# Key-sum reciprocals carried by the block-diagonal context mask, with a new order of turns

**Trace summary.** How to read it: one execution, slowest core, us unless ns; L and a number is a source line. 1 busy time by engine, 2 the same in 40 slices (tenths; PEclk the granted TensorE clock), 3 DMA queues, 4 the chain that set the end, 5 groups by cost and what they waited for, 6 DMA issues and landing times.

```text
span 139.4 us, 3167 instructions; the slowest of 8 cores (135.8 to 139.4 us)
## 1 busy us (share of the span) xinstructions
PE 112.1 (80%) x1268; PEld 87.7 (63%) x1268; DVE 98.3 (70%) x243; ACT 59.8 (43%) x125; POOL 39.6 (28%) x52
## 2 busy tenths in 40 slices
PE   0579986699997899477997899889997999857640
PEld 0577662587874667355784686668885798745430
DVE  0219796879799999856859879865975656244763
ACT  3700002308399665722036538151676353394330
POOL 6100002010109500436245134254022932223320
PEclk9999968689999999955599999999999999999985
DMA  3999999992497000000000000000000001000012
GB/s 91 211 294 278 290 299 248 293 411 110 104 213 138 5 0 0 7 0 0 0 0 0 0 0 2 5 0 0 0 5 5 2 0 38 5 5 0 5 37 76
DMA packets 4878, 11.07 MB, mean 79 GB/s; under 512 B 504, under 2 KB 3448, under 8 KB 4480
## 3 DMA queue, kind: packets, MB, share of 16 engines
q1 hardware_dynamic: 4304, 10.50, 27.2%
q10 hardware_dynamic: 560, 0.38, 1.1%
HBM read 10.33 MB, written 0.55 MB: 78 GB/s over the span
## 4 chain that ended last, share of the span: by engine, by line
PE 46%; issue 20%; DVE 14%; ACT 11%; POOL 5%; DMA 2%; POOLq 0%; DVEq 0%; ACTq 0%
PE bank L525 18%; PE bank L534 8%; PE bank L541 3%; PE bank L658 3%; DMA small<-in_small 2%; PE bank L673 2%; POOL z L365 2%; DVE prob L1028 2%; DVE nmax L1023 2%; ACT vbd L505 2%; PE bank L820 2%; PE bank L548 1%; PE bank L791 1%; DVE tmask L957 1%; PE bank L685 1%
## 5 line engine op out<-in xcount | busy, mean ns | idle before, releaser
L525 PE MATMUL bank<-ht,w 128*128 128x256 f32 x48 | 14.6, 465 | 1.9 <-ACT ht L451 1.1
L320 POOL TENSOR_TENSOR rstd<-mv,neg_half 128x2 f32<-128x2 f32 x8 | 5.6, 702 | 30.6 <-DVE mv L972 25.5
L525 PEld LDWEIGHTS bank<-ht,w 128*128 128x128 f32 x48 | 11.0, 237 | 4.7 <-ACT ht L451 1.5
L534 PE MATMUL bank<-w,ht 128*128 128x256 f32 x48 | 11.4, 383 | 0.8 <-ACT ht L488 0.7
L365 POOL TENSOR_TENSOR z<-z,max 128x320 f32<-128x320 f32 x8 | 5.8, 726 | 19.1 <-DVE max L1174 19.1
L525 PE MATMUL bank<-orow,w 128*128 128x80 f32 (+1 forms) x64 | 11.1, 329 | 0.1
L534 PEld LDWEIGHTS bank<-w,ht 128*128 128x128 f32 x48 | 9.0, 193 | 2.3 <-ACT ht L488 1.1
L525 PEld LDWEIGHTS bank<-orow,w 128*128 128x128 f32 x64 | 9.4, 191 | 1.0 <-ACT orow L491 0.3
L820 PE MATMUL bank<-ident,z 128*128 128x128 f32 x32 | 5.2, 285 | 4.1 <-ACT z L512 4.1
L569 PE MATMUL bank<-small,x 128*128 128x2 f32 x16 | 3.7, 351 | 5.8 <-DMA x<-in_x 5.8
L1170 DVE TENSOR_TENSOR z<-bank,tmask 128x160 f32<-128x160 f32 x16 | 4.4, 317 | 5.1 <-PE bank L807 5.1
(11 more groups left out here) (162 smaller groups left out, 272.1 us busy)
## 6 DMA issues: line engine op xcount, KB each, us to landing
w<-in_w SPq DMA_DIRECT2D x2, 1024.0 KB, 14.9
w<-in_w SPq DMA_DIRECT2D x1, 1792.0 KB, 24.8
sample_rows<-kept SPq DMA_DIRECT2D x2, 768.0 KB, 9.4
rowvec<-in_rowvec SPq DMA_DIRECT2D x1, 902.0 KB, 13.3
adj<-in_adj SPq DMA_DIRECT2D x1, 880.0 KB, 20.9
first_w<-in_first_w SPq DMA_DIRECT2D x1, 768.0 KB, 15.2
first_w<-in_first_w SPq DMA_DIRECT2D x1, 512.0 KB, 7.2
cond_row<-in_cond SPq DMA_DIRECT2D x2, 256.0 KB, 18.3
```

Of the source, the lines that this page charges most:

```text
L320: pool.tensor_tensor(rstd[g][:], mv[g][:, :, 1], neg_half[:], ALU.pow).then_inc(s[name + "_rs", g], 1)
L525: i = pe.matmul(dst[:, mh * n:(mh + 1) * n], W(name, k, mh * P, mh * P + P), rhs(k), start=(k == 0), stop=(k == KC - 1))
L534: i = pe.matmul(dst[:, t * C:(t + 1) * C], src[:, k, t * P:(t + 1) * P], W(name, k), start=(k == 0), stop=(k == KC - 1))
```

**Starting point.**

| | us |
|---|---|
| median of 3 runs (lowest to highest) | 140.32 (139.93 to 140.64) |
| the profiled execution's own time | 141.25 |
| its span on the slowest core, shown here | 139.4 (the 8 cores: 135.8 to 139.4) |
| busy: TensorE / VectorE / ScalarE / GpSimd | 112.1 / 98.3 / 59.8 / 39.6 |
| granted TensorE clock, mean of the span, this core | 0.922 |

**Task.**

```python
# per sample: 64 tokens x 256 channels; 16 heads of 16
x = _L0(x, cond)                       # scales the channels kept by a weighted draw
x = _L1(x, cond, ...)                  # conditioned norm, softmax attention over 64 tokens, norm
def _L2_cond_ref(x, emb, gate_msa, norm_g, norm_b, Wq, bq, Wk, bk, Wv, bv, emb_W, emb_b, sn_g, sn_b, out_W, out_b):
    ...
    xn = layer_norm(x, norm_g, norm_b)
    q = (xn @ Wq + bq).reshape(B, T, H, dh)
    k = (xn @ Wk + bk).reshape(B, T, H, dh)
    v = (xn @ Wv + bv).reshape(B, T, H, dh)
    q = jax.nn.softmax(q, axis=-1)
    k = jax.nn.softmax(k, axis=1)
    ctx = jnp.einsum('bnhd,bnhl->bhdl', k, v)
    y = jnp.einsum('bnhd,bhdl->bnhl', q, ctx).reshape(B, T, D)
    ...
    h = layer_norm(y, sn_g, sn_b) * (1.0 + scale) + shift
    h = jax.nn.silu(h) @ out_W + out_b
    return x + gate_msa * h
x = _L3(x, cond, mask, ...)            # two masked attentions over 20 keys, relu, residual
```

**Change tried.** GpSimd gets two new multiplies per group (`l2_kw0`, `l2_kw1`): each writes the mask times the key-sum reciprocals of one tile into `krec_bd`, an unused part of the buffer `kbd`. VectorE multiplies the context by `krec_bd` and not by the mask, in as many instructions as before. ScalarE copies the turned queries with one unscaled instruction. The four strings of `ORDER` are new from near their beginnings on, in all layers and not only around the changed steps.

```diff
--- before.py
+++ after.py
@@ -42,10 +42,10 @@
 
 
 ORDER = {
-    "act": "pipaa0a010i10i001a1001000111aa011a1i1000000110101101001100001000100a111101111111",
-    "pool": "ii01ii10aa0i000111a0010110010010a0a101110111",
-    "pe": "pqpqpqappqqpqpaqa0a0010011110a0001a00a10010101101111100a00000100110a11011001010010a00010010a1001001111101011111110111",
-    "dve": "ppqpqpqpqpaqa00a011001j0100101a10101000j101a11j10a1001100001000000110011011101110j011001001000111101111110011",
+    "act": "pipiia0ia01a00110101001001101a11010010001010a011010011010001010101a10aa110101111",
+    "pool": "iia001i1a0i0001ia110010010a11010101100011001a111",
+    "pe": "pqppqqappqqpqpaq0a0010a0111100010a1001a10011a0110a10110001001000a010110110010100100101010100101111100010aa11111001111",
+    "dve": "ppqppqqpqpqa0a010a1010a000011111100010011110jj10001a11000001000001001101j101110a1j011011001011100001111100111",
 }
 
 
@@ -61,7 +61,7 @@
     "l1_vectors": "l1_x l1_hv l1_kbd0 l1_kbd1 l1_h1 l1_a l1_x2",
     "l2_vectors": "l2_kmax l2_qb l2_qmax l2_vs l2_ksum l2_krec l2_qsum l2_qrec l2_ctxs0 l2_ctxs1 l2_yr0 l2_yr1 l2_hv l2_s0 l2_s1 l2_og l2_x3",
     "l3_vectors": "l3_nz l3_sf l3_kbd0 l3_kbd1",
-    "pool_sums": "l1_xb l1_hb l2_xb l2_ksub l2_qsub l3_qn l3_qb l3_sfb",
+    "pool_sums": "l1_xb l1_hb l2_xb l2_ksub l2_qsub l2_kw0 l2_kw1 l3_qn l3_qb l3_sfb",
     "norm_parts": "n1_st n1b_st n2_st n2b_st",
     "norm_moments": "n1_mv n1b_mv n2_mv n2b_mv",
     "norm_scale": "n1_rs n1b_rs n2_rs n2b_rs",
@@ -184,6 +184,7 @@
         qrec = per_group("qrec", [P, TG * H])
         ctxbd = [t[:].rearrange("p k h b r -> p (k h b r)")[:, 0:TG * KC * 2 * P].rearrange("p (b x l) -> p b x l", b=2, x=TG * KC) for t in kbd]
         yrow = x1
+        krec_bd = [t[:].rearrange("p k h b r -> p (k h b r)")[:, TG * KC * 2 * P:].rearrange("p (b x l) -> p b x l", b=2, x=TG * KC) for t in kbd]
         h2, e2, s2 = q1t, ht, eqt
         x3, x3t = ot, ht
         nz = per_group("nz", [P, TG])
@@ -346,6 +347,12 @@
                 pool.wait_ge(*done("l2_qmax", g))
                 qq = q2[g][:].rearrange("p t (h d) -> p (t h) d", d=D)
                 pool.tensor_tensor(qq, qq, bc(qmax[g][:], 2, D), ALU.add).then_inc(s["l2_qsub", g], 1)
+                for t in range(TG):
+                    yield
+                    pool.wait_ge(s["ld_mask"], 16)
+                    pool.wait_ge(*done("l2_krec", g))
+                    pool.tensor_tensor(krec_bd[g][:, :, 2 * t:2 * t + 2], bc(bc(mask_bd[:], 1, 2), 1, 2),
+                                       bc(krec[g][:, :, 2 * t:2 * t + 2].rearrange("p k b -> p b k"), 3, P), ALU.mult).then_inc(s[f"l2_kw{t}", g], 1)
                 yield
                 norm_scale("n2b")
                 yield
@@ -467,12 +474,7 @@
                 yield
 
                 act.wait_ge(*done("l2_eqt", g))
-                act.wait_ge(*done("l2_krec", g))
-                for k in range(KC):
-                    for b in range(GB):
-                        i = act.activation(eqt[g][:, k, b * S:(b + 1) * S], halves(A_)[:, k, b * S:(b + 1) * S], ACT.Copy,
-                                           scale=krec[g][:, k, b:b + 1])
-                i.then_inc(s["l2_eq", g], 1)
+                act.activation(eqt[g][:], halves(A_), ACT.Copy).then_inc(s["l2_eq", g], 1)
                 yield
                 act.wait_ge(s["p_gains"], 2)
                 act.wait_ge(*done("l2_yt", g))
@@ -1084,10 +1086,10 @@
                 both = pairs[g][1][:]
                 for t in range(TG):
                     yield
-                    dve.wait_ge(s["ld_mask"], 16)
+                    dve.wait_ge(*done(f"l2_kw{t}", g))
                     dve.wait_ge(*done("l2_ctx", g))
                     dve.tensor_tensor(ctxbd[g][:, :, 2 * t:2 * t + 2], both[:, :, t * C:(t + 1) * C].rearrange("p b (x l) -> p b x l", l=P),
-                                      bc(bc(mask_bd[:], 1, 2), 1, 2), ALU.mult).then_inc(s[f"l2_ctxs{t}", g], 1)
+                                      krec_bd[g][:, :, 2 * t:2 * t + 2], ALU.mult).then_inc(s[f"l2_ctxs{t}", g], 1)
                 for t in range(TG):
                     yield
                     dve.wait_ge(*done(f"l2_y{t}", g))
```

**Predicted.** It took two chains sharing every engine, with TensorE work alternating with waits in the second layer, as the bound, the changed step hardly. Sum: 140.3 - 0.3 (direct gain) - 0.7 (new turns) = 139.3 us, range 136.8 to 141.8 us.

**Outcome.** Run time went down by 1.4%.

| | before | after |
|---|---|---|
| median of 6 runs, us (lowest to highest) | 140.50 (139.93 to 141.00) | 138.53 (137.96 to 139.15) |
| ratio after to before, 95% interval | | 0.9864 (0.9832 to 0.9896) |
| span of the slowest core / median core in the profiled execution, us | 139.4 / 137.3 | 137.4 / 135.8 |

The kernel became 1.4% faster, 1.9 us.

What follows compares the result with a forecast made beforehand.

Steps and rivals of the forecast that it cites:

- What bounds the kernel: Second layer: two chains share every engine, TensorE work alternates with waits; group 0's product waits for VectorE's masked context.
- The direct gain: Second layer, one ScalarE copy for eight: product starts earlier, about 0.1 us in group 0, up to 0.33 in group 1.
- No net cost on GpSimd: Second layer: GpSimd's new multiplies, about 2.5 us per group, were counted as costing nothing net.
- The condition that it set: Second layer, GpSimd: the first multiply fits if its turn comes before the other group's residual sum.
- The strongest way to a slower end: GpSimd's multiplies ahead of the other group's subtractions delay an exponential about 1.3 us per group, tail gain lost: 142.0 us.
- Three pieces moved behind group 1's affinities: Third layer, TensorE: group 1's tail can start about 1.6 us earlier, part is given back, 0.7 us counted.
- The clock: Granted clock of 0.64 from 60 to 74 us, said to probably stay; no time counted for it.

**Why the time fell, and where the prediction was right and wrong.**

The prediction said 139.3 us, within 136.8 to 141.8; measured were 138.5 us. It forecast 1.0 us of gain and 1.9 us came, so its sum holds about half of what happened, and its terms came out differently from what it said. The range reaches from 3.7 us faster than the kernel before to 1.3 us slower, so that the time lies in it says little for the mechanism.

The main cause is the new order of turns in the third layer, not the changed arithmetic. With the new third-layer turns alone, on the kernel before, the time fell by 1.0% (ratio 0.9898, 0.9859 to 0.9937). With the changed kernel and the old third-layer turns 0.4% was left (0.9961, 0.9908 to 1.0015). All turns without the arithmetic gave the whole gain, 0.9872 (0.9806 to 0.9938). In the traces the third layer, from group 0's first affinity (the product of queries and keys) to group 1's last product, went from 34.7 to 33.4 us.

**What bounds the kernel.** The prediction said that the two groups share every engine and that the changed step hardly bounds it, since the product waits for VectorE's masked context and not for ScalarE's copies. In group 0 that held: after the change it still waits for the context, 0.95 us against 0.37 us, and from the start of the keys-and-values product to the start of that one it is 2.12 us in both. In group 1 that stretch became longer, 4.94 us against 4.50 us, with the old arithmetic under the new turns as well.

**The direct gain, 0.3 us of the sum.** It was put together from about 0.1 us in group 0 and up to 0.33 us in group 1, where the prediction read that ScalarE's copies released the product. The first part is seen under the new turns: with the old arithmetic the copies came last in group 0 and the product started after 2.20 us, with the new after 2.12 us. The second part failed. The 0.33 us was idle time of the weight loads. TensorE itself had no gap there: it was busy with a projection of group 0 until the product began, and nothing was to be gained. In the kernel before (core 7):

```profile
90.91 1.99 PE L534 MATMUL bank<-w,ht 128*128 128x256 f32 x8 [0.69 <-ACT ht L488]
...
92.83 0.66 PE L752 MATMUL bank<-kbd,eqt 128*64 128x128 f32 x8
```

No run's time shows a gain from the arithmetic: under the new turns it makes no difference that the intervals can tell (0.9864 with it, 0.9872 without), and under the old turns it made the kernel 1.2% slower (1.0117, 1.0048 to 1.0186).

**No net cost on GpSimd.** This failed as a general statement and held only for the changed kernel. The prediction counted GpSimd's time, 2.5 us per group (measured 2.1 us), and asked whether it has a free slot. It did not ask what VectorE does meanwhile. With the arithmetic alone and the two multiplies of group 1 back to back, a VectorE instruction of 0.42 us on the path took 1.25 us on all 8 cores, and TensorE's next product of that group came 0.85 us later. In the changed kernel the second multiply's turn is behind the next piece of GpSimd, and the same VectorE instruction takes 0.41 us. The condition that it set, a turn ahead of the other group's residual sum, was not needed: in the changed kernel the multiplies of group 0 stand behind that sum, start as it ends (74.03 us), and end at 76.08 us, just ahead of the keys-and-values product (76.14 us). The strongest way to a slower end was seen as a late exponential; the slow end that the run showed was this collision. Its price of 142.0 us is also not what its terms add up to (139.3 + 0.7 + 2 x 1.3 = 142.6 us), and it lies outside the stated range.

**Three pieces moved behind group 1's affinities, 1.6 us earlier start of the tail, 0.7 us counted.** The pieces are an affinity of group 0, a turning (the transpose of its softmax) and a weighing (the product with the values); the tail is what follows group 1's first affinity. The direction was right and the reason incomplete. Group 1's first affinity did come earlier against group 0's, by 17.70 - 16.67 = 1.03 us, the same on all 8 cores, and the tail behind it kept all of it and was 0.4 us shorter besides (17.00 to 16.62 us), where the prediction had it give more than half back. About half of that 0.4 us is the clock (below). So the term was sized at half of the 1.3 to 1.4 us that it came to. But moving the three pieces alone, with the rest of the order old, brought 0.28 us at that affinity and 0.4% in all: TensorE then stood still for group 1's own inputs. The other half of the reorder, which the prediction did not name, gives group 1 its output projection, residual and self projection 2 us earlier, so that its vector work lies under group 0's value products. Alone that half made the kernel 1.7% slower: group 0's pieces then wait for their softmax with nothing between them, 2.2 us in all against 0.7 us. In the traces each half removes the waits that the other exposes.

**The clock.** The prediction said that the low granted clock between 60 and 74 us probably stays. It stayed, somewhat shorter: before, four cores spent 10.2 us and four 3.4 us at half clock there; after, five spent 6.8 us and three 3.4 us. In the tail the records differ as well: before, all cores fell to half between 127.9 and 134.8 us, with the last products (ending at 133.4 us, median) partly inside; after, all fell between 134.0 and 137.2 us, behind the last products. The last weighing took 0.92 us before (median; 0.69 to 1.09) and 0.69 us on every core after, so 0.2 us of the tail's 0.4 us is the clock; from group 1's first affinity to its last turning the order brought 14.73 to 14.59 us. What moved the fall of the clock was not tried. The Trainium skill, "TensorE: Matmul & The Clock Gate", section "What's actually happening", says that the clock records hold two levels only, 1.2 and 2.4 GHz. The records of all 8 cores in these two traces agree, with 1.0 and 0.5 of full speed and nothing else. One other trace does not, and there the measurement decides: in the kernel that only fed group 1 early, cores 0 and 1 show 0.81 for 16.4 and 14.5 us from 120.7 and 120.9 us on. That is not why that kernel was slow, since its slowest core (141.4 us) shows only 1.0 and 0.5.

**What was overlooked.** The first layer's turns were not looked at. They brought group 1 out of that layer 5.5 us earlier (63.2 to 57.7 us), a far larger shift than the one that paid. No run shows that it paid: with the new turns and the arithmetic up to the third layer and the old turns in it, the ratio was 0.9961 (0.9908 to 1.0015). Group 0, which was 0.4 us earlier there, still took 33.1 us to the first product of its third layer (33.2 us before). Group 1 held its lead up to its second-layer key projection (76.8 to 71.4 us) and had lost it at its value projection (80.8 to 80.7 us), 3.6 us of it where the new order puts four pieces of group 0 between its key and its query projection.

**What stays open.** The third layer gives 1.3 to 1.4 of the 1.9 us, 0.2 us of it by the clock in the last product. All turns and third-layer turns alone (0.9872 and 0.9898) lie within each other's intervals, so the rest isn't assigned to the turns of the first two layers or to the shorter half-clock stretches there. A kernel with the arithmetic alone and the multiplies placed so as to miss the VectorE instruction was not tried. With the changed turns of the first two layers, where they miss it, the product behind it came as early as in the kernel before (3.60 against 3.59 us after the start of the group's output projection). Of the 1.2% that the arithmetic cost under the old turns, the 0.85 us is tied to the collision by the traces, and the earlier fall of the clock in the tail is not explained.

**What to carry to other kernels.**

When two chains share in-order engines, price a reorder by what each chain waits for when the moved piece is gone, and not by the length of the piece: 1.65 us moved off the front gave 0.28 us alone and, with the other chain fed early, a kernel 1.0% faster. A lead that one chain gains early can be lost in the order further on: here 3.6 us of a lead of 5.4 us went where the new order puts four pieces of the other chain between two projections. And before work goes to an idle GpSimd, look at which VectorE instructions with two operands in SBUF will run beside it.

**What the runs showed of the hardware.**

- VectorE's `scalar_tensor_tensor` of 128x256 with both tensors in SBUF took 1.25 us in place of 0.42 us when GpSimd had begun a multiply of 128x512 0.26 us before it (core 3: multiply 88.94 to 90.17 us, VectorE 89.20 to 90.45 us). One that began in the last 0.15 us of a multiply kept its 0.43 us. A VectorE `tensor_tensor` with one operand in PSUM and one in SBUF kept its 0.69 us beside the same multiplies. GpSimd's pair of multiplies took 2.23 us in place of 2.05 us. The Trainium skill, "SBUF — State Buffer", section "Who interferes with whom", says that a VectorE instruction with two SBUF inputs contends with a GpSimd instruction that reads SBUF. The trace agrees for the one that took 1.25 us, which ended 0.28 us behind the multiply.
- In the same run a VectorE `tensor_scalar` from SBUF to SBUF was also long: the two halves of a normalisation took 1.43 us together against 0.69 us in the kernel before. The first half, begun ahead of a new GpSimd multiply of group 0, kept its 0.36 us; the second, begun 0.05 us behind the start of that multiply, took 1.15 us on all 8 cores in place of 0.41 us.

```profile
75.00 1.43 DVE L980 TENSOR_SCALAR z<-x,mv,rstd 128x256 f32<-128x256 f32 x2
75.23 2.10 POOL L354 TENSOR_TENSOR kbd<-mask_bd,krec 128x512 f32<-128x512 f32 x2 [0.78 <-DVE krec L1080]
```

- GpSimd's multiply of a broadcast reciprocal by the mask took 1.05 us for 128x512 (2.05 us for two), less than the 1.27 us of a sum of two full operands of that size.
